# Writing the first bias table during the index stage, and taking nodes one edge pair later in the degree stage

**Profile.** The page is one execution under the profiler, slowest core; times in us unless marked ns, Lnnn a source line. Parts: engine busy times, 40 slices in busy tenths (PEclk is TensorE's granted clock), DMA queues, the critical chain, the costliest instruction groups (busy, mean ns, idle before and its releaser), DMA issues. The chain is left out here.

```text
span 11188.5 us, 166843 instructions
## 1 busy us (share of the span) xinstructions
PE 6818.7 (61%) x37142; PEld 5151.9 (46%) x37143; DVE 6203.6 (55%) x16099; ACT 4570.0 (41%) x8564; POOL 7175.4 (64%) x7581
## 2 busy tenths in 40 slices
PE   1004776676667679877768885544577654455553
PEld 1004666566567653355545554544455532223332
DVE  3334665566566656544445554333465557777776
ACT  1111222233233335444445553333355546665565
POOL 4656776777677730277776664777777675665562
PEclk6557888789788889999989997777788876666665
DMA  5997887799799978587767775877798723333332
GB/s 138 222 182 222 291 271 249 266 337 329 251 315 335 323 266 285 200 279 254 252 220 266 268 258 184 279 250 244 241 326 300 273 83 115 114 113 102 99 101 81
DMA packets 1864868, 2570.07 MB, mean 230 GB/s; under 512 B 255773, under 2 KB 1369141, under 8 KB 1864662
## 3 DMA queue, kind: packets, MB, share of 16 engines
q1 hardware_dynamic: 1134168, 1627.27, 44.3%
q10 hardware_dynamic: 504726, 564.87, 15.5%
q0 software_dynamic: 225792, 375.94, 10.8%
HBM read 1499.62 MB, written 1129.98 MB: 235 GB/s over the span
## 5 line engine op out<-in xcount | busy, mean ns | idle before, releaser
L1013 POOL DMA_INDIRECT sums_gcn<-m_result,m_idx x1176 | 1165.7, 991 | 432.1 <-issue 349.3
L1122 PE MATMUL m_n_bank<-k_ident,m_in_y 128*128 128x128 f32 x5488 | 851.8, 314 | 885.8 <-DMA m_in_y<-node_rows_c 378.0
L1005 POOL DMA_INDIRECT m_rows<-node_rows_a,m_idx x1176 | 1131.5, 962 | 339.5 <-issue 335.4
L1155 ACT ACTIVATE m_nodeT<-m_n_bank 128x512 f32<-128x512 f32 x980 | 534.8, 597 | 1729.6 <-PE m_n_bank L1122 1727.7
L1707 DVE TENSOR_TENSOR m_z<-m_n_bank,m_in_sums 128x512 f32<-128x512 f32 (+1 forms) x784 | 506.0, 686 | 1323.9 <-ACT m_o L1743 362.0
L1122 PEld LDWEIGHTS m_n_bank<-k_ident,m_in_y 128*128 128x128 f32 x5488 | 724.0, 163 | 975.7 <-issue 788.0
L1013 POOL DMA_INDIRECT sums_eve<-m_result,m_idx x784 | 763.1, 973 | 420.4 <-issue 229.7
L1013 POOL DMA_INDIRECT sums_sage<-m_result,m_idx x784 | 763.3, 974 | 262.9 <-issue 231.1
L1618 DVE SCALAR_TENSOR_TENSOR m_acc<-m_n_bank,m_scales,m_res_b 128x128 f32<-128x128 f32 (+1 forms) x2352 | 634.1, 341 | 489.5 <-PE m_n_bank L1140 431.7
L1005 POOL DMA_INDIRECT m_rows<-node_rows_b,m_idx x784 | 755.6, 964 | 226.2 <-issue 221.9
L1561 PE MATMUL m_gram<-m_y 128*128 128x129 f32 (+1 forms) x4800 | 690.4, 308 | 344.4 <-ACT m_y L1587 342.8
(11 more groups left out here) (296 smaller groups left out, 17601.6 us busy)
## 6 DMA issues: line engine op xcount, KB each, us to landing
m_in_sums<-sums_gcn SPq DMA_DIRECT2D x291, 512.0 KB
m_in_y<-node_rows_a SPq DMA_DIRECT2D x291, 512.0 KB
sums_gcn<-k_gcn_b SPq DMA_DIRECT2D x194, 512.0 KB
node_rows_a<-m_y ACTq DMA_DIRECT2D x194, 512.0 KB
m_in_x<-in_x_dram SPq DMA_DIRECT2D x194, 512.0 KB
m_in_y<-node_rows_b SPq DMA_DIRECT2D x194, 512.0 KB
sums_eve<-k_eve_b SPq DMA_DIRECT2D x194, 512.0 KB
m_in_sums<-sums_eve SPq DMA_DIRECT2D x194, 512.0 KB
```

What stands on the lines that cost most here:

```text
L1005: pool.indirect_dma_start(self.rows[b][:, t, :], None, self.table[:, :], bass.IndirectOffsetOnAxis(self.idx[s][:, t:t + 1], 0)).then_inc(s ...
L1013: pool.indirect_dma_start(self.node_sums[:, :], bass.IndirectOffsetOnAxis(self.idx[s][:, T + t:T + t + 1], 0), self.result[b][:, t, :], No ...
L1122: mm = pe.transpose(self.n_bank[i][:, t * P:t * P + n], self.buf["y"][i // 2][0:n, H * (i % 2) + t, :], self.k["ident"][0:n, 0:n])
L1155: act.activation(out, src, ACT.Copy).then_inc(self.n_turn_read, 1)
```

**Starting point.**

| | us |
|---|---|
| median of 3 runs | 11180.11 |
| the profiled execution, its time | 11190.81 |
| the profiled execution, its span | 11188.5 |
| index phase (first clear to last write of `ready`) | 39.96 to 82.17 |
| degree phase: first scan, first scatter, last store issue, next phase's first work | 93.25, 98.92, 904.12, 911.58 |
| index and degree phases together, until the next phase begins | 871.6 |

**Reference program.**

```python
def _gcn_conv(x, src, dst, ew, W, b):
    loop = jnp.arange(N, dtype=src.dtype)
    src2 = jnp.concatenate([src, loop])
    dst2 = jnp.concatenate([dst, loop])
    ew2 = jnp.concatenate([ew, jnp.ones((N,), dtype=ew.dtype)])
    deg = jax.ops.segment_sum(ew2, dst2, num_segments=N)
    dinv = jnp.where(deg > 0, jax.lax.rsqrt(jnp.maximum(deg, 1e-12)), 0.0)
    norm = dinv[src2] * ew2 * dinv[dst2]
    h = x @ W
    msg = norm[:, None] * h[src2]
    out = jax.ops.segment_sum(msg, dst2, num_segments=N)
    return out + b
...
x = _layernorm(x + graph_conv_net(x));  x = _layernorm(x + eve_net(x))
x = _layernorm(x + sage_net(x));        x = _layernorm(x + gat_net(x));  return x
```

**Patch.**

- `index_tables` gets a ScalarE block that issues all 98 writes of the bias row into `sums_gcn0`, without waiting for anything in that phase; the degree phase no longer issues them and only waits for them at its end.
- In the degree phase the node pairs of an edge pair are taken one edge pair later (`late=1` in place of `first_behind=3`), and they wait for the scatters of one edge pair earlier. After the last edge pair up to three node pairs are left in place of one.
- ScalarE copies each chunk's edge weights (2 x 1024) from SBUF into a PSUM bank, and VectorE's scan reads them there.

```diff
-def index_tables(nc, a, k, dram, sh):
+def index_tables(nc, a, k, dram, sh, first_sums, first_bias, first_filled):
...
+            @block.scalar
+            def _(act):
+                for c in range(sh.node_chunks):
+                    n = sh.rows(c)
+                    act.dma_start(node_rows(first_sums, c, sh), spread_slots(first_bias[0:n, :], [n, T, D])).then_inc(first_filled, 16)
...
-def merged_sweep(eng, k, sh, edge_unit, node_unit, first_behind=2):
+def merged_sweep(eng, k, sh, edge_unit, node_unit, first_behind=2, late=0):
...
     def slot_counts(par, q):
+        if late:
+            par, q = before(par, q)
         return [q, q, q, q] if par else [q, q, q - 1, q - 1]
     def unit(par, q):
         j = 2 * q + par
         edge_unit(j, par, q, 4, 4 if not isinstance(j, int) or j else 0)
-        if not isinstance(j, int) or j >= first_behind:
+        if not isinstance(j, int) or j - late >= first_behind:
             if node_unit:
-                nodes(ready(j - 1 if not isinstance(j, int) or j > first_behind else 1), ready(j), slot_counts(par, q))
+                nodes(ready(j - 1 - late if not isinstance(j, int) or j - late > first_behind else 1), ready(j - late), slot_counts(par, q))
...
-        nodes(ready(full - 1), ready(full), slot_counts(0, full // 2))
+        nodes(ready(full - 1 - late), ready(full - late), slot_counts(0, full // 2))
...
-    nodes(ready(full), last, all_slots)
+    nodes(ready(full - late), last, all_slots)
...
     def scan(self, dve, j, par, q, i):
         if i == 0:
             dve.wait_ge(self.mask_in[par], 16 * q + 16)
-            dve.wait_ge(self.ew_in[par], 16 * q + 16)
+        dve.wait_ge(self.in_bank, c + 1)
...
         dve.tensor_tensor_scan(self.sums[i][:, :], self.k["same_run"][0:2, bass.ds(c * CH, CH)],
-                               self.pairs[par][:, i * CH:(i + 1) * CH], start, ALU.mult, ALU.add).then_inc(self.summed, 1)
+                               self.pairs_bank[i][:, :], start, ALU.mult, ALU.add).then_inc(self.summed, 1)
...
     def scalar(self, act, j, par, q, halves, back):
+        for i in range(halves // 2):
+            c = 2 * j + i
+            if i == 0:
+                act.wait_ge(self.ew_in[par], 16 * q + 16)
+            if used_before(c, 2):
+                act.wait_ge(self.summed, c - 1)
+            act.activation(self.pairs_bank[i][:, :], self.pairs[par][:, i * CH:(i + 1) * CH], ACT.Copy).then_inc(self.in_bank, 1)
...
     def node_scalar(self, act, m, scattered):
...
-        for b in range(2):
-            c = m * 2 + b
-            n = sh.rows(c)
-            act.dma_start(node_rows(self.fill_table, c, sh), spread_slots(self.fill_row[0:n, :], [n, T, D])).then_inc(self.filled, 16)
...
-                merged_sweep(act, k, sh, lambda *u: ph.scalar(act, *u), lambda *u: ph.node_scalar(act, *u), first_behind=3)
+                merged_sweep(act, k, sh, lambda *u: ph.scalar(act, *u), lambda *u: ph.node_scalar(act, *u), late=1)
                 for b in range(2):
                     act.wait_ge(ph.stored[b], 16 * sh.node_pairs + 16)
-                act.wait_ge(ph.filled, 16 * sh.node_chunks)
+                act.wait_ge(first_filled, 16 * sh.node_chunks)
```

More of the change, by code:

```diff
@@ L1810, with __init__ @@
 class Degrees(Phase):
-    def __init__(self, nc, k, dram, sh, x, out, fill):
+    def __init__(self, nc, k, dram, sh, x, out):
         super().__init__(nc, "deg")
         self.k, self.dram, self.sh, self.x_dram, self.out_dram = k, dram, sh, x, out
-        self.fill_table, self.fill_row = fill
     def __enter__(self):
@@ L1829, in __enter__ @@
         self.sums_bank = [self.ps(f"sums_bank{b}", [P, T, 2]) for b in range(2)]
+        self.pairs_bank = [self.ps(f"pairs_bank{i}", [2, CH]) for i in range(2)]
+        self.in_bank = self.sem("in_bank")
         self.x = [self.sb(f"x{b}", [P, T, D]) for b in range(2)]
@@ L1844, in __enter__ @@
         self.low_scaled, self.high_scaled = self.pair("low_scaled"), self.pair("high_scaled")
-        self.filled = self.sem("filled")
         return self
@@ L2034, in node_vector, with degrees @@
             dve.tensor_tensor(k["dinv_sq"][:, column, :].rearrange("p o t -> p (o t)"), self.dinv[:, b, :], self.dinv[:, b, :], ALU.mult)
-def degrees(nc, k, dram, sh, x, out, fill):
-    with Degrees(nc, k, dram, sh, x, out, fill) as ph:
+def degrees(nc, k, dram, sh, x, out, first_filled):
+    with Degrees(nc, k, dram, sh, x, out) as ph:
         with nc.Block() as block:
@@ L2047, in _ @@
                 sp.wait_ge(ph.constants_set, 4)
-                merged_sweep(sp, k, sh, lambda *u: ph.sync(sp, *u), lambda *u: ph.load(sp, *u), first_behind=3)
+                merged_sweep(sp, k, sh, lambda *u: ph.sync(sp, *u), lambda *u: ph.load(sp, *u), late=1)
             @block.tensor
@@ L2065, in _ @@
                 dve.wait_ge(ph.constants_set, 4)
-                merged_sweep(dve, k, sh, lambda *u: ph.vector(dve, *u), lambda *u: ph.node_vector(dve, *u), first_behind=3)
+                merged_sweep(dve, k, sh, lambda *u: ph.vector(dve, *u), lambda *u: ph.node_vector(dve, *u), late=1)
                 dve.wait_ge(ph.e_step, 4)
@@ L2514, in build @@
         load_constants(nc, a, k)
-        index_tables(nc, a, k, dram, sh)
+        first_filled = nc.alloc_semaphore("first_filled")
+        index_tables(nc, a, k, dram, sh, dram["sums_gcn0"], k[bias_of["gcn0"]], first_filled)
         def fill(n):
@@ L2519, in build @@
         x = a["x"]
-        degrees(nc, k, dram, sh, x, dram["scaled_rows"], fill("gcn0"))
+        degrees(nc, k, dram, sh, x, dram["scaled_rows"], first_filled)
         gcn_conv(nc, k, dram, sh, "m0", 0, x, x, rows_a, None, k["bn1"], fill=fill("gcn1"))
```

**Forecast.** The prediction took the degree phase as bound by transfers and waits of node loads for scatters, then by GpSimd's scatters. In sum the phases would shrink by about 95 us, to 11085 us, range 11035 to 11145.

**After the run.** Run time stayed within half a per cent, up by 0.33%.

| | before | after |
|---|---|---|
| median | 11161.16 us (24 runs, 11136.08 to 11185.34) | 11200.93 us (24 runs, 11171.16 to 11231.54) |
| ratio | | 1.0033, 95% interval 1.0024 to 1.0041 |
| the profiled execution's time, its span | 11190.81, 11188.5 | 11168.66, 11166.6 |
| first scatter of degrees starts | 98.9 us | 239.8 us |
| first gather of the next phase starts | 913.4 us | 940.6 us |

The change makes the kernel slower by 0.33%, some 37 us of 11161. The two profiled executions taken alone say the opposite (11188.5 and 11166.6). The reason is the last row of the table: the phases that the change doesn't touch took 49 us longer in the profiled execution of before (10275.1 to 10226.0). So the traces are read up to the start of the next phase, and the totals by the medians.

A forecast was written before the change was run, and what follows sets the result against it.

The forecast's parts named there:

- that is what comes off a phase bound by transfers: 100 us: Degree phase: bias writes moved ahead fill idle DMA time, some 92 us plus perhaps 15, taking 100 us off, end near 810.
- if ScalarE can't hand over all 98 writes at once: Index phase's barrier: it waits for ScalarE, all 49 chunks come after 245 us, and the degree phase ends up to 868.
- the case of no hold: Index phase's barrier: the bias writes don't delay it, and the degree phase, 100 us shorter, ends near 810 us.
- the next bound is GpSimd: Degree phase: 392 scatters at 1.175 us with about 0.3 us between take 578 us; the phase ends at 782 to 800.
- The wait of node loads for scatters: Degree phase: taking nodes one pair later removes most of this 266.9 us wait, letting GpSimd run closer to its bound.
- ScalarE's copies, two per edge pair, fit in its idle time: Degree phase, ScalarE: the copies of edge weights to PSUM fit in its idle time; no size given.
- The stated way to the other side: Bias writes hold the index barrier until about 250 us, old pace of 31 us per edge pair follows: 11220 us.

**Why the prediction was wrong.**

The prediction was 11085 us, faster by about 95 us; measured was 11201 us, slower by 0.33%. The two steps that failed: that the bias writes could run beside the degree phase's work without holding it up, and that after a hold the degree phase would run at the pace of GpSimd's scatters.

**The main cause: ScalarE can't hand over the bias writes faster than they are transferred, so they held the index phase's barrier for 125 us.** ScalarE was issuing without a break from 39.9 to 221.2 us, 181 us for 98 writes. The index work was done at 97.1 us, and all other engines then stood still at the barrier for 125 us. With the index work itself 14 us later, the first scatter of degrees moved from 98.9 to 239.8 us, by 141 us. With just 26 of the 98 writes in the index phase and the rest spread over the degree phase, all else as in the change, the wait at the barrier was 1.5 us and the kernel took 11104.3 us, 0.36% faster than the kernel before (interval 0.17 to 0.55%). With only the writes moved it was 0.73% slower, and with all of the change but the move it was level (0.9991, 0.9978 to 1.0004).

**Where the time went, in four terms.** Read as the start of the first scatter and the time from there to the next phase's first gather, one trace each: the hold and slower index loads put the start 141 us later. Without the bias writes the degree phase falls from 814.5 to 739.6 us, which gives back 75. Taking nodes one edge pair later brings it to 660.1, another 79. The copies to PSUM bring it up to 700.8, which costs 41. The sum is 27 us later; the ratio of the runs says 37. Single traces can't decide such a difference: the rest of the span, which no version touches, took from 10224 to 10275 us in the six traces. The 79 us are what is left after a cost at the end: with nodes taken one edge pair later 31 us lie between the last scatter and the next phase (three node pairs, as forecast at 10 us each), with the old order 15 and 19.

**The step "that is what comes off a phase bound by transfers: 100 us" failed.** It counted the idle DMA time that the writes would fill, 107 us, as time that comes off the end of the phase. That holds only if the degree work runs beside the rest of the writes. It was held back instead, so all 181 us of the writes but the 57 us under the index work stood alone on the path, 124 us. What they had cost inside the degree phase was less than that: 75 us with the old node order. The likely reason is that they filled time that other waits left open: SyncE's node loads waited for scatters 266.9 us with the writes in the phase and 295.9 us without them. So "bound by transfers" was too strong, and a full DMA share (0.99 and 1.02) did not show it.

**The case "if ScalarE can't hand over all 98 writes at once" was named and then given too little weight.** For it the prediction had 868 us as the end of the degree phase, still earlier than before (912). The end of the writes was right (225 to 250 us forecast, 221 measured), and so was the barrier that waits for them; the end of the phase was 939. Yet the case of no hold, with an end near 810, was the one that made the forecast. The trace of before had a row to weigh it by, though only indirectly, since there the bias writes never stood more than two in a row (count, then shortest, median and longest issue in ns):

```profile
L2009 ACTq DMA_DIRECT2D sums_gcn<-k_gcn_b x98: 563/1038/5280, 161.3 to 905.4; - x98
```

An issue that takes up to 5.3 us says that ScalarE can't always hand a write over at once.

**The step "the next bound is GpSimd", 578 us for the 392 scatters, failed for the kernel as changed.** From the first scatter to the end of the last it took 669 us. The scatters and their gaps of 0.3 us were 500 of that; 168 us GpSimd waited for the sums that VectorE prepares. What kept VectorE back was above all the new copies: with them taken out, ScalarE and VectorE still waited for node stores to land, even a little longer (290 and 256 us in place of 270 and 242), yet GpSimd's wait for VectorE fell to 58 us and the stretch to 629 us, of which 561 were scatters and gaps. So the forecast of GpSimd's bound was nearly right for the kernel without the copies. The waits for node stores come from the buffers: there is one output buffer for each half of a node pair. The wait of node loads for scatters did fall, from 266.9 to 15.0 us, as forecast. What that was worth shows in two kernels with the writes in the index phase and without the copies: 0.73% slower than the kernel before with the old node order, 0.14% slower with the new one. With the bias writes in the degree phase, the new order and the copies together brought nothing measurable.

**The step "ScalarE's copies, two per edge pair, fit in its idle time" failed.** ScalarE had the time, but each copy stands in order behind ScalarE's waits for the stores, and 22 loads of its function table, 1.28 us each, stood ahead of copies. The scans waited 74 us for the copies. Without the copies the kernel was 0.14% slower than the kernel before, with them 0.33%; the difference of 0.0019 has an uncertainty of about 0.0014, from the two intervals. The copies did one thing well: with them a scatter took 1.00 us on average, with scans from SBUF 1.17 us, in all traces of either kind. By the Trainium skill, "SBUF — State Buffer", Who interferes with whom, a VectorE instruction with two inputs in SBUF contends with a GpSimd instruction that reads SBUF. The traces agree: the means were 1.166 to 1.175 us against 0.998 to 1.002 us, and the difference lies in the scatters that ran beside a scan (2.0 to 2.2 us against 0.97 us on average). The gain fell on an engine that was waiting anyway.

**The stated way to the other side was what happened in its first half; its number was met by luck.** It had a hold until about 250 us, the old pace of 31 us per edge pair afterwards, and 11220 us. With the writes alone moved the kernel took 11218.9 us. But 25 edge pairs at 31 us after 250 us would end at 1025 us, 113 us later than before, and not the 40 us that the forecast added. The measured pace after the hold was 29.6 us per edge pair (739.6 us for 25) in place of 32.6. And the forecast added its 40 us to 11180, while the kernel before took 11141 beside the measured 11219, a loss of 78 us.

What stays open: whether a second pair of output buffers would take away the waits for node stores; it wasn't tried. Nor was the split of the writes combined with scans from SBUF, which might be the best of these versions.

**What to carry to other kernels.**

A block of DMA issues that waits for no semaphore can still occupy its engine for as long as the transfers take, as these 98 did for 181 us. Before moving bulk writes under a short phase, compare bytes divided by the measured rate (51 MB at 285 GB/s, 180 us) with that phase's length (57 us), and put in only what fits ahead of the barrier (26 of the 98 here). Idle DMA time is worth filling only while the work on the critical path can still go on. A cheap copy on an idle engine is not free when that engine works in order behind long waits, and faster instructions on an engine that is held up by others bring little.

**What the runs showed of the hardware.**

- ScalarE's queue took in bias writes of 512 KB at the pace of their transfer almost from the start: the first two issues took 0.68 us each, the third 1.3, the fifth 1.95, and all 98 of them 181 us, 1.85 us each, while the DMA engines moved 285 GB/s. This row is the group of those issues between 39 and 60 us in the changed kernel (count, then shortest, median and longest in ns):

```profile
L379 ACTq DMA_DIRECT2D sums_gcn<-k_gcn_b x13: 682/1697/2243, 39.9 to 59.6; - x13
```

- Transfers of another queue were slowed too: the edge data that began to load at 42.8 us were used by VectorE from 50.1 us before and from 64.0 us after, 7 and 21 us later, and nearly all issues of SyncE's queue grew from 0.25-0.40 to 0.7-1.5 us. That is 14 of the 141 us.
- The bias writes alone ran at 285 GB/s with a DMA share of 1.01. In the degree phase of the kernel before, a DMA share of 0.90 went with 196 GB/s, and in its late stretch 1.02 with 141 GB/s. A full share of busy time did not mean the same bytes.
- A scatter is 0.97 us long in most cases in every trace. In the kernels whose scans read both inputs from SBUF, the 50 to 60 scatters beside a scan took 2.0 to 2.2 us on average; where the scan's second input was in PSUM, the about 100 beside a scan took 0.97 us. All others took 1.01 to 1.02 us in either kind. Two moments, the first of the kernel without the copies, the second of the changed kernel:

```profile
241.55 2.34 DVE L1952 TENSOR_TENSOR_SCAN deg_sums<-k_same_run,deg_sums,deg_pairs 2x1024 f32<-2x1024 uint8 x1
242.36 2.49 POOL L1883 DMA_INDIRECT degree<-deg_deg_slot,deg_place_slot  x1 [14.42 <-DVE deg_deg_slot L1960]
...
241.45 2.33 DVE L1952 TENSOR_TENSOR_SCAN deg_sums<-k_same_run,deg_sums,deg_pairs_bank 2x1024 f32<-2x1024 uint8 x1
242.57 0.97 POOL L1883 DMA_INDIRECT degree<-deg_deg_slot,deg_place_slot  x1 [0.30 <-issue]
```
